# Level 1's closing normalisation: gain, offset and centring inside the feed-forward, one operation per tile behind it

## What was changed

Five things are done differently.

- TensorE makes the gain and offset rows at the head of `l1f`, into the PSUM tile that later takes the down-projection (`p_y`), and ScalarE copies them to SBUF. The first `down` waits for these copies.
- GpSimd adds the offset to the whole of `core.x` in place, in `l1f`, chunk by chunk, as soon as the copy is there.
- VectorE centres each chunk of `text.data` in place behind its store and multiplies it by the gain: (text - mean) x gain, one operation per tile (`scalar_tensor_tensor`).
- In `l1o` VectorE alone works, apart from ScalarE's square root: per tile one operation, text x rstd + x, written into `x`, then the statistics of all 16 tiles, then their aggregates, without loops and without the chunk-wise store.
- The row matmuls, GpSimd's two operations per chunk, the normalisation pass and the buffers `xn`, `xb` and `scaled` of `l1o` are gone.

```diff
     with Scratch(core, "l1f") as s:
+        gain, bias = s.sb("gain", [P, D]), s.sb("bias", [P, D])
...
             def _(pool):
                 moe.on_gpsimd(pool)
                 pool.wait_ge(moe.drawn, 4)
+                pool.wait_ge(rows_ready, 2)
+                for c in range(NC):
+                    at = slice(c * TC, (c + 1) * TC)
+                    pool.tensor_tensor(core.x[:, at, :], core.x[:, at, :], wide(bias[:].unsqueeze(1), [P, TC, D]), ALU.add)\
+                        .then_inc(offset_added, 1)
+                pool.wait_ge(offset_added, NC)
...
                 def down(c):
                     if has(c, -1, NC):
                         pe.wait_ge(stored, (c - 1) * STORE_STEPS + 1)
+                    else:
+                        pe.wait_ge(rows_ready, 2)
...
+                pe.matmul(p_y[:, 0, :], core.ones_row[:], core.row("l1_g_out"), start=True, stop=True)
+                pe.matmul(p_y[:, 1, :], core.ones_row[:], core.row("l1_b_out"), start=True, stop=True).then_inc(rows_done, 1)
                 turn(0)
                 up(0)
...
                 on_act_rstd(act)
+                act.wait_ge(rows_done, 1)
+                act.copy(gain[:], p_y[:, 0, :]).then_inc(rows_ready, 1)
+                act.copy(bias[:], p_y[:, 1, :]).then_inc(rows_ready, 1)
...
                     store(dve, c, lambda out: dve.tensor_tensor(out, text.data[:, bass.ts(c, TC), :], p_y[:], ALU.add))
+                    dve.wait_ge(rows_ready, 1)
+                    for t in range(c * TC, (c + 1) * TC):
+                        dve.scalar_tensor_tensor(text.data[:, t, :], text.data[:, t, :], text.mv[:, t, 0:1], gain[:],
+                                                 ALU.subtract, ALU.mult).then_inc(centered, 1)
...
+                dve.wait_ge(centered, NT)
 
     with Scratch(core, "l1o") as s:
...
                 on_dve_rstd(dve)
-                dve.wait_ge(rows_done, 1)
-                dve.tensor_copy(gain[:], p_rows[:, 0:D]).then_inc(rows_ready, 1)
-                dve.tensor_copy(bias[:], p_rows[:, D:2 * D]).then_inc(rows_ready, 1)
-
-                def body(c):
-                    dve.wait_ge(xb_ready, c + 1)
-                    dve.wait_ge(scaled_ready, c + 1)
-                    if has(c, 1, NC):
-                        norm(dve, c + 1).then_inc(xn_ready, 1)
-                    store(dve, c, lambda out: dve.tensor_tensor(out, xb[:], scaled[:], ALU.add))
-
-                norm(dve, 0).then_inc(xn_ready, 1)
-                peeled(dve, NC, body)
+                for t in range(NT):
+                    dve.scalar_tensor_tensor(core.x[:, t, :], text.data[:, t, :], text.rstd[:, t:t + 1], core.x[:, t, :],
+                                             ALU.mult, ALU.add).then_inc(stored, 1)
+                for t in range(NT):
+                    dve.wait_ge(stored, t + 1)
+                    dve.bn_stats(stats[:, t, :], core.x[:, t, :]).then_inc(stats_ready, 1)
+                for t in range(NT):
+                    dve.wait_ge(stats_ready, t + 1)
+                    last = dve.bn_aggr(core.mv[:, t, :], stats[:, t, :])
+                last.then_inc(stats_ready, 1)
+                dve.wait_ge(stats_ready, NT + 1)
```

More of the change, by code:

```diff
@@ L1505, in stage_l1_ffn @@
         p_y = s.ps("p_y", [P, TC, D])
-        xn_ready, x_turned, hT_ready, h_done, g_ready, y_done, stored = s.sems_of(
-            "xn_ready x_turned hT_ready h_done g_ready y_done stored")
+        xn_ready, x_turned, hT_ready, h_done, g_ready, y_done, stored, rows_done, rows_ready, offset_added, centered = s.sems_of(
+            "xn_ready x_turned hT_ready h_done g_ready y_done stored rows_done rows_ready offset_added centered")
         store = TileStore(core, s, stored, text, TC)
@@ L1587, in _ @@
                     body(c)
+                dve.wait_ge(centered, NT)
     with Scratch(core, "l1o") as s:
         on_act_rstd, on_dve_rstd = token_rstd(core, s, text)
-        gain, bias = s.sb("gain", [P, D]), s.sb("bias", [P, D])
-        norm = Normed(core, s, TC, text)
-        scaled, xb = s.sb("scaled", [P, TC, D]), s.sb("xb", [P, TC, D])
-        p_rows = s.ps("p_rows", [P, 2 * D])
-        rows_done, rows_ready, xn_ready, xb_ready, scaled_ready, stored = s.sems_of(
-            "rows_done rows_ready xn_ready xb_ready scaled_ready stored")
-        store = TileStore(core, s, stored, tiles=TC)
+        stats = s.sb("stats", [P, NT, 6])
+        stored, stats_ready = s.sems_of("stored stats_ready")
         with nc.Block() as block:
-            @block.tensor
-            def _(pe):
-                pe.matmul(p_rows[:, 0:D], core.ones_row[:], core.row("l1_g_out"), start=True, stop=True)
-                pe.matmul(p_rows[:, D:2 * D], core.ones_row[:], core.row("l1_b_out"), start=True, stop=True).then_inc(rows_done, 1)
             @block.scalar
@@ L1606, in _ @@
                 on_act_rstd(act)
-            @block.gpsimd
-            def _(pool):
-                def chunk(c):
-                    if has(c, -1, NC):
-                        pool.wait_ge(stored, (c - 1) * STORE_STEPS + 1)
-                    pool.tensor_tensor(xb[:], core.x[:, bass.ts(c, TC), :], wide(bias[:].unsqueeze(1), [P, TC, D]), ALU.add)\
-                        .then_inc(xb_ready, 1)
-                    pool.wait_ge(xn_ready, c + 1)
-                    pool.tensor_tensor(scaled[:], norm.xn[:], wide(gain[:].unsqueeze(1), [P, TC, D]), ALU.mult).then_inc(scaled_ready, 1)
-                pool.wait_ge(rows_ready, 2)
-                chunk(0)
-                with pool.Fori(1, NC) as c:
-                    chunk(c)
             @block.vector
```

## The program it belongs to

```python
xt = x_text + y
h = layernorm(xt, g_ffn, b_ffn)
h = gelu(h @ W1 + b1, approximate=False) @ W2 + b2
xt = xt + h
return layernorm(xt, g_norm_out, b_norm_out)
# and outside: x = x + _L1_xattn_ref(_layernorm(x), ...), then x = x + _L1_ffn_ref(_layernorm(x), ...)
```

## Baseline

| | us |
|---|---|
| median of three runs | 1216.51 |
| the three runs | 1213.11 to 1216.75 |
| the profiled execution, its own time | 1219.08 |
| its span, from the first instruction to the last | 1217.1 |
| VectorE busy | 819.1 (67%) |
| TensorE busy | 802.9 (66%) |
| ScalarE busy | 408.8 (34%) |
| GpSimd busy | 384.7 (32%) |
| mean granted TensorE clock | 0.761 of full |

### Its profile

How to read it: one execution, slowest core, us unless ns; L and a number is a source line. 1 busy time by engine, 2 the same in 40 slices (tenths; PEclk the granted TensorE clock), 3 DMA queues, 4 the chain that set the end, 5 groups by cost and what they waited for, 6 DMA issues and landing times. The chain is left out here.

```text
span 1217.1 us, 20836 instructions
## 1 busy us (share of the span) xinstructions
PE 802.9 (66%) x7404; PEld 586.4 (48%) x7404; DVE 819.1 (67%) x2428; ACT 408.8 (34%) x752; POOL 384.7 (32%) x483
## 2 busy tenths in 40 slices
PE   4884687477776964915759926644979999932232
PEld 2563343255553863604448923513567787730121
DVE  4997476688885995565458855666535565558985
ACT  4885531323222102303222214231544444422220
POOL 2444898123234022031724420001002221213553
PEclk9998798555557966955579975775979999985555
DMA  8300000000000004000154420000000000000000
GB/s 315 137 2 2 1 0 1 1 1 1 1 1 0 1 1 75 12 0 33 50 158 154 162 93 1 1 1 0 1 1 3 2 2 3 2 1 1 9 9 18
DMA packets 23014, 38.22 MB, mean 31 GB/s; under 512 B 2514, under 2 KB 13235, under 8 KB 22308
## 3 DMA queue, kind: packets, MB, share of 16 engines
q1 hardware_dynamic: 20644, 32.24, 8.3%
q0 software_dynamic: 2272, 4.69, 1.2%
HBM read 18.37 MB, written 8.33 MB: 22 GB/s over the span
## 5 line engine op out<-in xcount | busy, mean ns | idle before, releaser
L360 ACT ACT_TABLE_LOAD x9 | 11.5, 1283 | 163.7 <-PEq L150 163.7
L2921 POOL TENSOR_TENSOR l3x_probs<-l3x_E,l3x_inv 128x1024 f32<-128x1024 f32 x16 | 30.9, 1933 | 103.6 <-DVE l3x_inv L2960 103.6
L2946 DVE TENSOR_REDUCE l3x_top<-l3x_p_s 128x8 f32<-128x512 f32 x32 | 20.6, 685 | 59.5 <-PE l3x_p_s L2792 59.5
L1935 POOL DMA_INDIRECT moe_replies<-l1gb_inbox x39 | 37.9, 972 | 58.7 <-DVE l1gb_inbox L2070 54.5
L1459 DVE SCALAR_TENSOR_TENSOR l1m_yT<-l_modT,s4d_kernel,l1m_yT 128x1008 f32<-128x1008 f32 (+26 forms) x54 | 52.1, 1045 | 0.0
L1981 PE MATMUL l1gb_p_h<-l1gb_xT,l1gb_w_now 128*128 128x128 f32 x312 | 44.2, 286 | 7.6 <-issue 5.3
L2024 ACT ACTIVATE l1gb_hidden<-l1gb_hidden 128x512 f32<-128x512 f32 x39 | 24.6, 631 | 72.6 <-DVE l1gb_hidden L2056 67.0
L1402 PE MATMUL l1m_p_conv<-l_modT,l1m_diag 128*128 128x288 f32 (+35 forms) x288 | 46.7, 323 | 2.3 <-DVE l1m_yT L1449 2.3
L671 POOL TENSOR_TENSOR l0x_kspread<-l0x_kT,l0x_groupmask 128x512 f32<-128x512 f32 x32 | 32.7, 1042 | 48.7 <-ACT l0x_kT L598 48.7
L915 PE MATMUL l0f_p_h<-l0f_hpad,l0f_taps 128*128 128x512 f32 x96 | 47.5, 644 | 0.1
L1402 PEld LDWEIGHTS l1m_p_conv<-l_modT,l1m_diag 128*128 128x128 f32 x288 | 44.1, 204 | 6.6 <-DVE l1m_yT L1449 3.1
(11 more groups left out here) (648 smaller groups left out, 2553.1 us busy)
## 6 DMA issues: line engine op xcount, KB each, us to landing
l1gb_w_now<-params_l1w SPq DMA_DIRECT2D x39, 256.0 KB, 2.3
params_l1w<-in_l1w SPq DMA_DIRECT2D x2, 2048.0 KB, 12.2
moe_slots<-l1f_blank SPq DMA_DIRECT2D x1, 2535.0 KB, 15.9
l1gb_inbox<-moe_slots SPq DMA_DIRECT2D x9, 260.0 KB, 5.3
params_l3x<-in_l3x SPq DMA_DIRECT2D x1, 2048.0 KB, 22.0
l1g_rows<-moe_replies SPq DMA_DIRECT2D x8, 256.0 KB, 5.3
params_l2x<-in_l2x SPq DMA_DIRECT2D x1, 1028.5 KB, 16.2
x<-in_x SPq DMA_DIRECT2D x4, 256.0 KB, 4.1
```

Source lines behind the costliest of these rows:

```text
L1935: pool.indirect_dma_start(moe.replies[:, :], bass.IndirectOffsetOnAxis(inbox[:, j, D:D + 1].bitcast(I32), 0), outbox[:, j, :], None).then_ ...
L2921: pool.tensor_tensor(Pn[:], E[:], wide(inv[:].rearrange("p a j -> p j a").unsqueeze(3), [P, J, 2, S]), ALU.mult)\
```

## Measured

Change in run time: -0.59%.

The change takes 1208.95 us (median of eight runs, 1206.66 to 1214.61) where the kernel before takes 1216.57 beside it (eight runs, 1212.26 to 1219.04): ratio 0.9941, 95% interval 0.9925 to 0.9956. That is 7.2 us less (5.4 to 9.1), where 10.1 were forecast. The profiled execution took 1207.31 us, its span 1205.2.

The account below looks back on a forecast made before the run. Stages between barriers add up, each worth its longest chain. l1o gives 12.5 us, l1f loses 0.6 + 0 + 0.6 + 0.1 + 1.1 = 2.4: 10.1 less, 1206.4 us from the median 1216.51, range 1203.0 to 1211.5.

Parts of the forecast that it names:

- signs of being right: l1o about 11 us, sixteen fused operations in 4.2, l1f 2 to 3 longer, clock 1.00 from 479 to l1f's end.
- l1o, 23.75 to 11.2: Closing block: 2.9 us start-up plus 8.3 of VectorE runs make 11.2; 12.5 us fall away (8.4 to 12.7).
- Rival B: In l1o and the centring, fused operations with both operands in SBUF do not overlap: l1o 15.3 us, time 1211.4; chance 0.10.
- Row matmuls, 0.6: Head of l1f: making gain and offset rows before chunk 0's transposes costs TensorE 0.6 us (0.4 to 1.5).
- If it rises at the same moment: First up-projection of l1f: with the clock's rise unmoved, near 478.4, half of the row matmuls' delay is returned.
- GpSimd's additions, 0: In l1f, four additions beside VectorE's normalisation of chunk 1 cost 0, at most 0.4 us, covered by chunk 0's up-projection.
- price of 0.4 us: Shared-port rule in l1f: if all four normalisation instructions stand behind an addition, 0.4 us is lost, sum 9.7.
- Centring, 0.6 + 0.1 + 0 + 1.1: l1f, VectorE: 1.1 us per chunk; the path loses 0.6, 0.1, 0 and 1.1 us behind chunks 0 to 3.
- Rival A: l1f: a gap before chunk 2's transposes halves TensorE's clock, 6.2 to 9.6 us a chunk, 1218.8 to 1225.6; chance 0.03.
- Rival C: The next stage takes the gain back, or l1o's start-up is longer than its rows: 1216.5, no change; chance 0.05.

Follow-up runs that it names:

- e8_rows_twice: The change with its pair of row matmuls made twice, one behind the other, ahead of the transposes: 1206.73 us, ratio 0.9945 to the kernel before.
- e7_rows_in_gap: The change with its row matmuls behind chunk 0's four transposes, run twice: 1207.68 and 1207.60 us, ratios 0.9949 and 0.9937 to the kernel before.
- e1_rows_early: The change with its two row matmuls at the head of TensorE's list, where it idles: 1205.72 us, ratio 0.9916 to the kernel before.
- e4_block_alone: Feed-forward of the kernel before; l1o rewritten, with rows, GpSimd's additions and all sixteen centrings in it: 1210.28 us, ratio 0.9956 to the kernel before.
- e2_centre_late: The change with chunks 0 to 2 centred one chunk later, chunk 3 in l1o; run twice: 1208.62 and 1207.37 us, ratios 0.9943 and 0.9928.
- e3_both: The change with row matmuls at the head of TensorE's list and the centring late: 1203.32 us, ratio 0.9895 to the kernel before.
- e9: The change with row matmuls early and all sixteen centrings in l1o, GpSimd's additions left in l1f: 1207.28 us, ratio 0.9938 to the kernel before.

## Afterwards

### Why the prediction was right, and where its sum was off

The direction, the place and most of the size were right: l1o gives, l1f takes, and none of the rivals happened. The sum missed by 2.2 us (7.9 in the two blocks of the profiles, 10.1 forecast), and two of its own signs of being right failed: l1f grew by 4.2 us and not by 2 to 3, and the clock was not yet at 1.00 where it had been before, 11 us behind the table load.

- **l1o, 23.75 to 11.2.** 11.42 measured: start-up 2.9, the runs 8.46 instead of 8.3. The spacing taken from level 0's feed-forward was right for operands that both lie in SBUF, 4.29 us for sixteen against 4.2. Rival B is false. The next stage's square root started 1.21 us behind the block, 0.27 more than before, so the gain by the square roots is 12.1 and not 12.5.
- **Row matmuls, 0.6.** This step failed: "If it rises at the same moment". The four passes delayed the transposes by 1.22 us, within the range to 1.5 but above the 0.85 of a stream; e8_rows_twice shows that 0.85 is the price of a pair inside its own kind, and 0.37 more are lost at the changes from count matmuls to rows and from rows to transposes. The greater part is the clock: it rose at 13.8 instead of 10.4 us. In e7's pair a rise 3.1 us later (10.7 and 13.8) cost 1.5 us, half of it; in the change it came 3.4 us later, so 1.7 by the same share (an estimate). By e8's rule, half of the 1.22 us is 0.6. Together that is the 2.3 us that chunk 1's transposes were late and that e1_rows_early gives back. The forecast assumed that the moment would hold, named no row for it, and the term came out above its own range (0.4 to 1.5).
- **GpSimd's additions, 0.** Right, by their cover: the normalisation ended 2.3 us before TensorE wanted it. All four instructions stood behind an addition each, as the rule about the shared port has it, but its price of 0.4 us did not appear. The forecast let all four follow the last addition, to end at 481.2, 13.2 us after the table load; in fact only the last one did, and they ended 0.08 us behind it, at 12.5. Of the cover of 2.3 us the greater part was luck, made by the late clock: with the rows early 0.6 us are left, and chunk 1 is turned at 12.47 us, no later than before. e4_block_alone shows the same meeting without a cover, at 4.0 us.
- **Centring, 0.6 + 0.1 + 0 + 1.1.** Chunk 1's store moved by 0.43 us more than chunk 0's, chunk 3's transposes by 0.16 more, then nothing until the last centring, 1.2: 1.8 in all, and e2_centre_late and e3_both give back 1.6 to 1.8.
- **Rival A, the clock falls.** It did not: 1.00 from 491.90 to 492.90, through the idle spell of 0.77 us, and 1.00 in the late chunk. The Trainium skill (TensorE: Matmul & The Clock Gate, Why this matters for your kernels) warns of idle gaps between bursts that are longer than this one, a limit that the prediction left out; the trace does not contradict it. The clock did take its toll, but at its rise and not by a fall; no rival had that.
- **Rival C** is false but for the 0.27 us: the next two stages took 185.7 and 110.5 us before, and 185.1 and 109.5 now.

What stays open: what decides between the two moments of the clock's rise, where e7's two executions of one kernel differ; and why the timed medians of e2, e4, e7 and e9 lie nearer to the change than their two blocks do. Stages that no edit touches differ between profiled executions, also of one kernel (the stage from l1ga to level 2's attention took 186.3 us in e7_rows_in_gap's profile and 185.1 in the change's, the mean clock was 0.761 and 0.769), and 2 us is the intervals' half width.

### What to carry to other kernels

A few short matmuls ahead of the first long one of a stage can cost more than their own time, because the clock may then rise later: here they held up the transposes by 1.2 us and cost 2.3. Put them where TensorE waits anyway, with room, and look at the granted clock of the following microseconds and not only at TensorE's list. Work given to GpSimd beside VectorE is priced by which of VectorE's instructions it meets and whether anybody waits for these: here the same four additions cost nothing in one place and 4.0 us in another. A new operation that nobody waits for belongs behind those that someone does: the same centrings, one normalisation later, were free.

### What the runs showed of the hardware that was not expected

- The clock's rise in this stage fell at one of two moments, 10.4 to 10.7 or 13.7 to 14.1 us after the table load, in all fourteen profiled executions (read from the mean clock of stretches of half a microsecond). It came early in the six that began the up-projection by 7.6 us, late in the six that began it at 8.8 or later, and once each way in the two that began it at 7.8.
- Between two consecutive additions of GpSimd (about 1.27 us each) one instruction of VectorE got through: four normalisations took 4.55 us beside four additions and 4.56 beside eight. In these runs the price went by the number of VectorE's instructions that met an addition, not by how long GpSimd was busy.
